# Three attention loops written out step by step, and ScalarE's crossed copies taken from SBUF

### Which function is being tuned?

```python
x = x + 0.5 * ffn(layernorm(x))      # rmsnorm -> latent attention with rotary -> rmsnorm -> top-1 of 4 experts
x = x + attn(layernorm(x))           # latent attention: 16 heads of 8, plus 32 rotary columns shared by the heads
x = x + 0.5 * ffn(layernorm(x))

def apply_rope(x):                   # inside ffn, on queries and on keys
    x1, x2 = x[..., :half], x[..., half:]
    return concat([x1 * cos - x2 * sin, x1 * sin + x2 * cos], axis=-1)
# scores are causal; softmax; out = (w @ v) @ Wo
```

### Which lines change?

Every step of the three attention stages is written out, with constants where the loop had values of a register. In an FFN stage ScalarE's first copy gives the bank back to TensorE; ScalarE waits for that copy itself, then makes the two crossed copies from `rot1` in SBUF, and a new semaphore tells GpSimd of them.

```diff
-            full = s["first"] + s["last_at"] // SLOTS, s["first"] + B + s["first_at"] // SLOTS
-            full = full[0] + (full[1] - full[0]) % 2, full[1]
+            stop = s["first"] + B + s["last_at"] // SLOTS
             begin(eng, s)
-            for t in range(start, full[0]):
-                step(t, t % 2)
-            with eng.Fori(0, (full[1] - full[0]) // 2) as i:
-                for n in range(2):
-                    step(2 * i + (full[0] + n), (full[0] + n) % 2)
-            stop = s["first"] + B + s["last_at"] // SLOTS
-            for t in range(full[1], stop):
+            for t in range(start, stop):
                 if after is None or t < stop - AHEAD:
                     step(t, t % 2)
                     continue
...
                             if now := due(s, t, par, slot, at[name + "_cos"]):
-                                pool.wait_ge(s[name + "_taken"], now[0] + 1)
+                                pool.wait_ge(s[name + "_turned"], now[0] + 1)
                                 pool.tensor_tensor(rot1[:, :], rot1[:, :], const("fcos"), ALU.mult).then_inc(s[name + "_cos"], 1)
                             if now := due(s, t, par, slot, at[name + "_sin"]):
-                                pool.wait_ge(s[name + "_taken"], now[0] + 1)
+                                pool.wait_ge(s[name + "_turned"], now[0] + 1)
...
-                    act.activation(rot1[:, :], ps_mix[:, :], ACT.Copy)
-
                     half = P // 2
-                    act.activation(rot2[0:half, :], ps_mix[half:P, :], ACT.Copy)
-                    act.activation(rot2[half:P, :], ps_mix[0:half, :], ACT.Copy).then_inc(s[use + "_taken"], 1)
+                    act.activation(rot1[:, :], ps_mix[:, :], ACT.Copy).then_inc(s[use + "_taken"], 1)
+                    act.wait_ge(s[use + "_taken"], b + 1)
+                    act.activation(rot2[0:half, :], rot1[half:P, :], ACT.Copy)
+                    act.activation(rot2[half:P, :], rot1[0:half, :], ACT.Copy).then_inc(s[use + "_turned"], 1)
```

More of the change, by code:

```diff
@@ L349, in macaron_program @@
                   "o_ready o_taken resid_in stored ln_link ln_root ")
-        FFN_ONLY = ("y_ready y_saved q_taken q_cos q_sin k_taken k_cos k_sin lat_ready lat_taken lat_link lat_root lat_normed "
+        FFN_ONLY = ("y_ready y_saved q_taken q_turned q_cos q_sin k_taken k_turned k_cos k_sin lat_ready lat_taken lat_link lat_root lat_normed "
                     "lT_ready lT_taken half_in halved route_link route_root n2_ready n2T_ready n2T_taken lg_ready choose_link "
```

### What does the profiler show before the change?

One profiled execution on the slowest core, in us unless ns is written; L12 is line 12 of the kernel. 1 busy time (PEld: TensorE's weight loads), 2 busy tenths in 40 slices (PEclk: granted clock), 3 DMA queues, 4 the chain that ended last, 5 costly groups with the idle time before them and its releaser, 6 DMA issues. The chain is left out here.

```text
span 2903.1 us, 65588 instructions
## 1 busy us (share of the span) xinstructions
PE 2405.7 (83%) x18143; PEld 1312.9 (45%) x18207; DVE 1816.1 (63%) x7878; ACT 1676.1 (58%) x2766; POOL 1762.0 (61%) x2114
## 2 busy tenths in 40 slices
PE   1689887888985957999999999958998898899498
PEld 0244444344444843444444545523444344444287
DVE  3678776777852226666666666547786787787122
ACT  1267776676762433655555555535776676677344
POOL 6578877797643454444434443366887797784344
PEclk9999999999997977999999999968999999999699
DMA  2233423342414847565555555223333343332276
GB/s 71 68 90 80 101 64 83 81 93 72 94 36 155 246 123 149 106 128 113 125 115 118 118 112 119 55 51 88 79 85 89 74 92 74 78 84 59 90 235 187
DMA packets 229141, 296.12 MB, mean 102 GB/s; under 512 B 25220, under 2 KB 193611, under 8 KB 219632
## 3 DMA queue, kind: packets, MB, share of 16 engines
q1 hardware_dynamic: 217024, 264.45, 39.2%
q0 software_dynamic: 11392, 27.36, 2.8%
q10 hardware_dynamic: 432, 0.92, 0.1%
HBM read 211.03 MB, written 83.97 MB: 102 GB/s over the span
## 5 line engine op out<-in xcount | busy, mean ns | idle before, releaser
L1427 DVE CUSTOM_DVE_ANT_0 masked<-ps_max,con 128x512 bf16<-128x512 f32 (+3 forms) x3072 | 1396.5, 487 | 588.3 <-PE ps_max L1159 494.2
L829 ACT ACTIVATE probs<-ps_scores 128x1024 f32<-128x1024 f32 x960 | 973.3, 1020 | 526.0 <-PE ps_scores L1141 260.2
L1159 PE MATMUL ps_max<-kstack,qstack 112*128 112x512 bf16 (+3 forms) x3072 | 792.5, 314 | 149.0 <-DVE mx L1427 129.8
L626 POOL TENSOR_SCALAR_AFFINE_SELECT probs<-probs 128x512 f32<-128x512 f32 x768 | 479.0, 639 | 559.0 <-ACT probs L829 557.5
L1141 PE MATMUL ps_scores<-qstack,kstack 113*128 113x512 bf16 (+3 forms) x3072 | 677.4, 303 | 39.8 <-ACT probs L829 21.7
L1159 PEld LDWEIGHTS ps_max<-kstack,qstack 112*128 112x128 bf16 x3072 | 265.4, 101 | 643.1 <-DVE mx L1427 496.8
L1181 PE MATMUL ps_pv<-probs,vones 128*18 128x512 f32 (+3 forms) x6144 | 544.7, 447 | 5.8 <-POOL probs L626 4.8
L1141 PEld LDWEIGHTS ps_scores<-qstack,kstack 113*128 113x128 bf16 x3072 | 280.3, 98 | 188.1 <-ACT probs L829 50.9
L1427 DVE DVE_READ_ACCUMULATOR2_ANT mx<- 128x1 f32 x3072 | 253.4, 83 | 0.1
L1144 PE MATMUL ps_scores<-qrope,krope 128*128 128x384 bf16 (+3 forms) x960 | 247.7, 295 | 0.0
L1181 PEld LDWEIGHTS ps_pv<-probs,vones 128*18 128x18 f32 x6144 | 124.8, 97 | 240.9 <-issue 207.5
(11 more groups left out here) (158 smaller groups left out, 3026.1 us busy)
## 6 DMA issues: line engine op xcount, KB each, us to landing
probs<-wexp_dram SPq DMA_DIRECT2D x70, 578.0 KB
kstack<-k_dram SPq DMA_DIRECT2D x576, 64.0 KB
q_dram<-qparts SPq DMA_DIRECT2D x48, 384.0 KB, 2.5
k_dram<-kparts SPq DMA_DIRECT2D x48, 384.0 KB, 2.6
qstack<-q_dram SPq DMA_DIRECT2D x96, 192.0 KB
tok<-sorted_dram SPq DMA_DIRECT2D x70, 257.0 KB, 3.2
qstack<-r_dram SPq DMA_DIRECT2D x64, 256.0 KB
kstack<-r_dram SPq DMA_DIRECT2D x64, 256.0 KB
```

What stands on the lines that cost most here:

```text
L626: last = pool.affine_select(out=v, in_=v, compare_op=ALU.is_ge, fill=0.0, base=0, pattern=[[0, 4], [1, P]], channel_multiplier=-1)
L829: act.activation(probs[quad % 2][:, piece, :], ps_scores[c % 2][:, :], ACT.Exp, scale=s["scale"])\
L1159: last = pe.matmul(ps[:, k * width:(k + 1) * width], qstack[par][0:s["krows"], h + k, i * P:(i + 1) * P], kstack[par][0:s["krows"], h + k, ...
L1427: last = dve.tensor_tensor_reduce(masked[n % 2][:, k * width:(k + 1) * width], ps_max[n % 2][:, k * width:(k + 1) * width], const("mask")[ ...
```

### How fast was the old version?

| | before |
|---|---|
| median time | 2895.42 us |
| profiled execution, its own time | 2905.18 us |
| span of the profile | 2903.1 us |
| granted TensorE clock, mean | 0.939 |
| instructions | 65588 |
| busy: PE / PEld | 2405.7 us (83%) / 1312.9 us (45%) |
| busy: DVE / ACT / POOL | 1816.1 us (63%) / 1676.1 us (58%) / 1762.0 us (61%) |
| instruction queues q8 and q14 | 293 packets, 3.39 MB |

### Did it help?

Faster: a run takes 4.5% less time than it did.

The kernel takes 2767.26 us (four runs, 2760.96 to 2772.14) against 2895.88 us before (2893.24 to 2906.18): 0.9548 of the time, 95% interval 0.9516 to 0.9580, or 128.6 us less. The forecast was 2760 us, with a range of 2715 to 2810.

A forecast was written before the change was run, and what follows sets the result against it. TensorE was taken as the attention stages' busiest engine, VectorE's row maxima close behind, each waiting for the other through two buffers. Terms of 95 + 15 + 25 = 135 us off 2895 gave 2760 us, range 2715 to 2810.

The forecast's parts named there:

- The gaps are the turns of the loops: In a1's loop VectorE's unexplained waits of 6.82 and 8.85 us, 101.15 us apart, are the loop's turn, every second step.
- The stretch from 200 to 300 us: Taken as written-out code: 744 TensorE matmuls at clock 1.00, against 651 at 0.93 in 100 us of the loop.
- The size of a jump: In a1 and a3 each turn costs 9.5 us, from 7 to 9 by the gap and some 12 by counts.
- the number of jumps: Ten turns in a1 and a3 together, giving 95 us off.
- The loop of the middle stage: In a2 TensorE's work dips from 18.98 to 16.30 us of 20 once a turn: 2.5 us in six turns, 15 us.
- The copies: Crossed copies leave the bank's path: 25 of TensorE's 58 us of waiting won, the engine being held elsewhere by VectorE and GpSimd.
- ScalarE's wait for its own copy: In queries and keys, estimated at 0.4 us for each of 64 turns; in the slower case it delays exponentials by 26 us.
- The way to be slower: VectorE's gap is instruction supply, so nothing is won there, and ScalarE's wait adds 26 us: 2921 us; chance of slower 0.02.

### Why was the prediction right, and which of its terms were not?

The forecast was 135 us less, to 2760 us; 128.6 us less was measured, at 2767.26 us. The main cause is that the engines no longer jump back over the long body of the attention loops: with that part of the change alone the kernel took 2813.01 us against 2899.6 us, 86.6 us of the gain. With the copies alone it took 2862.77 us, 36.8 us less. The prediction had 110 and 25 us for the two parts. That the sum came out within 7 us is luck: two terms were off in opposite directions.

**The gaps are the turns of the loops: right.** The prediction read VectorE's gaps of 6.8 and 8.9 us, about 100 us apart, as the turn of the loop. With VectorE alone written out, and four engines still looping, every step of the first attention stage's loop fell to 44.4 us, where three in a row had been 53.2, 46.0 and 55.7 us. With four steps to a turn, steps without a jump took 44.4 us and the one with a jump 52.5 us, so it isn't the looped code as such, with its waits against values of a register, that is slow. The stretch from 200 to 300 us, which the prediction calls written out, ends inside the first turn: two steps of 44.4 us before the first gap, at 357 us, begin at about 268 us. What it set side by side was looped steps with a jump and steps without one, and that is what matters.

**The size of a jump was right, the number of jumps was not.** The prediction put 9.5 us, chosen between 7 to 9 us by the gap and 12 by the counts, on each of ten turns in the two FFN attention stages, 95 us. Measured over the same 11 steps, writing the loops out saved 38.7 us in the first and 37.7 us in the second, 76.4 us. A loop of five turns jumps back four times, so that it is eight jumps of 9.6 us. The step that failed is the count, not the price. The eight gaps of VectorE are 7.2 us in the mean, so the price is 2.4 us above them. That fits TensorE's clock: after the first gap TensorE worked from 364.9 to about 369.5 us at a granted clock of 0.50, and half of these 4.6 us, an estimate of 2.3 us, is lost. No run separates it from other causes.

**The loop of the middle stage: about right in size, by two errors, and on another engine.** Predicted were 15 us, six turns of 2.5 us; 16.4 us were saved, and six turns jump back five times, so that a jump came to 3.3 us. Four kernels with VectorE and TensorE written out took 616.2 to 619.8 us in this stage, so the 16.4 us are known to some 4 us. The prediction took the dip of TensorE's work there without saying whose jump it was. With VectorE alone written out this stage stayed at 636.9 us (636.2 before); with TensorE written out too it fell to 616.2 us. So TensorE's own gaps, of 1.8 to 2.4 us, had to go; TensorE alone was not written out.

**The copies: the mechanism right, the term too small.** Predicted were 25 of TensorE's 58 us of waiting; alone the copies gave 36.8 us, and on top of the written-out loops 42 us (128.6 less 86.6). The wait fell to 10.0 us, and an FFN step from 44.4 to 42.8 us. The prediction expected much of it to come back as waits for VectorE and GpSimd. Against the kernel with only the loops written out, TensorE's waits for the exponentials did rise, from 27.7 to 45.3 us, but its waits for VectorE fell from 76.9 to 61.4 us. ScalarE's wait for its own copy, which the prediction put at 0.4 us without a row for it, cost little. Its rows before and after, from the straight copy to the exponential behind it:

```profile
342.75 0.60 ACT L853 ACTIVATE rot<-ps_mix 128x512 f32<-128x512 f32 x1
...
344.58 1.02 ACT L829 ACTIVATE probs<-ps_scores 128x1024 f32<-128x1024 f32 x1
```

```profile
339.79 0.60 ACT L847 ACTIVATE rot<-ps_mix 128x512 f32<-128x512 f32 x1
340.43 0.63 ACT L849 ACTIVATE rot<-rot 64x512 f32<-64x512 f32 x1
341.06 0.63 ACT L850 ACTIVATE rot<-rot 64x512 f32<-64x512 f32 x1
341.72 1.03 ACT L822 ACTIVATE probs<-ps_scores 128x1024 f32<-128x1024 f32 x1
```

From start to start that is 1.83 us before and 1.93 us after: the crossed copies take 0.63 us from SBUF where they took 0.59 us from PSUM, and between the straight copy's end and the first crossed copy lie 0.04 us.

**The way to be slower did not come.** It was that the gap is a supply of instructions that a longer program lacks as often. The written-out kernel shows no gap of VectorE above 0.4 us before a maximum, although its two instruction queues moved 3.79 MB where the looped one's moved 3.39 MB. A supply of instructions the gap may well be, but then one that is short only behind a jump.

**What makes a jump long.** With all steps written out, and 13 two-turn loops of one instruction put into VectorE's program at the places of the old jumps, the kernel took 2814.38 us, against 2813.01 us without them, and a step with such a loop was 0.4 us longer: a jump as such is cheap, one back over two steps of code is not.

### What carries over to other kernels?

A gap "issue" that returns at an even distance and at the same instruction can be the turn of a loop: count the jumps back (turns less one), and price each by the step that holds it against a step that doesn't, since idle TensorE and its clock add to the gap (9.6 us a jump here, for gaps of 7.2 us). In a pipeline of several engines not every engine has to be written out; here VectorE and TensorE alone gave 2809.99 us, the same as all five (2813.01 us). A bank that several copies read is given back by the first if the others can read that copy; here the engine's wait for its own copy was 0.04 us, and the next engine's waits for the bank fell from 58.4 to 10.0 us.

### What did the runs show that was not expected?

- The longer program costs no visible supply of instructions, and a loop of four steps to a turn moved more over the instruction queues than the written-out program: 2.64 and 1.69 MB against 2.39 and 1.40 MB.
- The same jump costs different engines in different stages. VectorE's gaps are 6.7 to 8.9 us in the first stage, and all of that loss went with VectorE's jumps. They are 4.2 to 4.5 us in the middle stage, and taking out VectorE's jumps alone won nothing there (636.9 us against 636.2). TensorE's gaps of 1.8 to 2.4 us had to go as well, for 16.4 us over five jumps. With four steps to a turn, which left two of these jumps in, the middle stage took 620.5 us, 0.7 us more than with none (619.8), so its loss is not a fixed price for each jump.
- After 6.5 us without work TensorE was still at 1.2 GHz between 366 and 368 us and back at 2.4 GHz between 370 and 372 us, so a stall of another engine costs twice: once as idle time, once as slow matmuls.
